# A graph attention layer on one core: TensorE's 48 heads as a straight program in place of two nested loops

**Profile.** The page is one execution under the profiler, slowest core; times in us unless marked ns, Lnnn a source line. Parts: engine busy times, 40 slices in busy tenths (PEclk is TensorE's granted clock), DMA queues, the critical chain, the costliest instruction groups (busy, mean ns, idle before and its releaser), DMA issues. The chain is left out here.

```text
span 2637.7 us, 88246 instructions
## 1 busy us (share of the span) xinstructions
PE 2460.6 (93%) x39896; PEld 2313.8 (88%) x39896; DVE 2304.5 (87%) x2225; ACT 2177.1 (83%) x2611; POOL 2.9 (0%) x18
## 2 busy tenths in 40 slices
PE   5899899999999999989999989999899999999997
PEld 2444599999999999989999989999899999999997
DVE  5576799898899898898899898998998899989887
ACT  1288898898888898888889788889889889889885
POOL 0000000000000000000000000000000000000000
PEclk9999999999999999999999989999999999999998
DMA  6678764445655446665456564456564455332210
GB/s 192 190 224 271 255 211 165 169 141 198 230 201 179 159 161 210 212 209 187 140 177 216 175 233 164 139 179 220 173 238 156 146 197 196 130 127 84 90 59 34
DMA packets 261105, 463.93 MB, mean 176 GB/s; under 512 B 14664, under 2 KB 186696, under 8 KB 242248
## 3 DMA queue, kind: packets, MB, share of 16 engines
q1 hardware_dynamic: 260688, 457.55, 51.1%
HBM read 387.71 MB, written 69.80 MB: 173 GB/s over the span
## 5 line engine op out<-in xcount | busy, mean ns | idle before, releaser
L1098 PE MATMUL ps<-shared 128*128 128x130 f16 x36864 | 2167.6, 222 | 119.0 <-issue 79.4
L1098 PEld LDWEIGHTS ps<-shared 128*128 128x128 fp8e4 x36864 | 2143.9, 98 | 125.8 <-issue 125.6
L478 ACT ACTIVATE shared<-s1b,n 128x1024 int8<-128x1024 f32 x864 | 916.6, 1137 | 23.0 <-PE ps L1098 23.0
L478 ACT ACTIVATE shared<-z,n 128x1024 int8<-128x1024 f32 x864 | 915.2, 1137 | 18.3 <-PE ps L1098 18.3
L745 DVE TENSOR_TENSOR shared<-shared,adjt 128x2048 int32<-128x2048 int32 x288 | 658.8, 2287 | 155.9 <-ACT shared L478 155.5
L753 DVE TENSOR_TENSOR shared<-shared,adjt 128x2048 int32<-128x2048 int32 x288 | 657.9, 2284 | 0.0
L733 DVE TENSOR_SCALAR shared<-s1b,sc 128x1024 int8<-128x1024 f32 x288 | 203.1, 747 | 51.1 <-PE ps L1098 51.1
L474 ACT CAST z<-ps 128x512 int32<-128x512 f32 x120 | 69.7, 581 | 204.8 <-PE ps L1006 204.7
L733 DVE TENSOR_SCALAR shared<-z,sc 128x1024 int8<-128x1024 f32 x288 | 203.0, 747 | 0.0
L641 DVE TENSOR_SCALAR adj_f<-adj_in 128x2048 uint8<-128x2048 int32 x144 | 175.7, 1220 | 13.6 <-PE ps L1006 12.8
L1070 PE MATMUL ps<-shared 128*128 128x512 f32 x384 | 168.8, 596 | 0.0
(11 more groups left out here) (104 smaller groups left out, 639.0 us busy)
## 6 DMA issues: line engine op xcount, KB each, us to landing
shared<-v_scratch SPq DMA_DIRECT2D x144, 1040.0 KB, 7.7
adj_in<-in_adj_dram SPq DMA_DIRECT2D x144, 1024.0 KB, 7.7
adjt_scratch<-z SPq DMA_DIRECT2D x120, 256.0 KB, 6.9
adjt<-adjt_scratch SPq DMA_DIRECT2D x30, 1024.0 KB, 9.1
v_scratch<-z SPq DMA_DIRECT2D x12, 1040.0 KB, 6.2
z<-in_x_dram SPq DMA_DIRECT2D x48, 256.0 KB, 3.0
s1b<-negs_scratch SPq DMA_DIRECT2D x24, 512.0 KB, 6.5
z<-negs_scratch SPq DMA_DIRECT2D x24, 512.0 KB, 7.8
```

The source lines that it names most:

```text
L478: return act.activation(cmp_i8[s % 3][:, c * IB:(c + 1) * IB], s1b[n % 2], ACT.Sign, bias=n2[:, h, s * SEG + c:s * SEG + c + 1])
L1098: return pe.matmul(ps[:, r // PER_BANK, at:at + REG], m[:, c * IB + t * P:c * IB + (t + 1) * P], V[hp][:, s * SEG + c, sg], start=first, s ...
```

**Timings so far.**

| | us |
|---|---|
| median of 3 runs | 2634.32 (2628.94 to 2643.45) |
| the profiled execution | 2639.51 |
| its span, first to last instruction | 2637.7 |
| PE busy | 2460.6 (93%) |
| DVE busy | 2304.5 (87%) |
| ACT busy | 2177.1 (83%) |

**Computes.**

```python
h      = einsum('ni,hif->hnf', x, W)               # x 6144x512, W 8x512x64
s1, s2 = (h * a1).sum(-1), (h * a2).sum(-1)        # one number per head and node each
scores = leaky_relu(s1[:, :, None] + s2[:, None, :], 0.2)
att    = softmax(where(adj[None] > 0, scores, -9e15), axis=-1)
out    = einsum('hnm,hmf->hnf', att, h)            # side by side: 6144x512
return layernorm(x + elu(out))
```

**Modification.** PE's three loops become one Python loop over the 48 heads, so that its program holds every head. `head` takes the head's number, and every semaphore count it waits for is a constant. The increments of `passed_pe` go. `turn_unit` stands where it stood, with the same unit numbers. No other engine's program changes.

```diff
             def turn_unit(g, parity):
...
-                if not isinstance(g, int) or g >= 2:
+                if g >= 2:
                     pe.wait_ge(adj_evac, g - 1)
-                pe.sem_inc(passed_pe, 1)
...
-            def head(b, h2, hp, produce):
-                n = b * NH + h2 * 2 + hp
+            def head(n):
+                hp = n % 2
...
-                        pe.wait_ge(v_loaded[hp][s // 2], (b * (NH // 2) + h2) * 16 + 16)
+                        pe.wait_ge(v_loaded[hp][s // 2], n // 2 * 16 + 16)
                     if s == 0:
                         pe.wait_ge(evac_a, n + 1)
-                    pe.sem_inc(passed_pe, 1)
...
                     i.then_inc(seg_used, 1)
-                    if produce and s % 2 == 0:
-                        turn_unit(b * UNITS + h2 * (2 * UPH) + UNITS + UPH * hp + s // 2, (UPH * hp + s // 2) % 2)
-
-            with pe.Fori(0, NB - 1) as b:
-                with pe.Fori(0, NH // 2) as h2:
-                    for hp in range(2):
-                        head(b, h2, hp, True)
-            with pe.Fori(0, NH // 2) as h2:
-                for hp in range(2):
-                    head(NB - 1, h2, hp, False)
+                    g = UNITS + n * UPH + s // 2
+                    if s % 2 == 0 and g < NB * UNITS:
+                        turn_unit(g, g % 2)
+
+            for n in range(NHEADS):
+                head(n)
```

More of the change, by code:

```diff
@@ L254, in bass_gat @@
         flag_set = sem("flag_set")
-        passed_pe = sem("passed_pe")
         g_first_out = sem("g_first_out")
```

**Predicted.** PE was taken as the bound, losing time at 22 backward branches, with DVE and ACT close behind. Gains of 73.4, 19.7 and 13.8 us, together 106.9, gave 2532.6 for the profiled execution, 2528 against the median; own range 2517 to 2545, widened to 2512 to 2566.

**Outcome.** Run time went down by 3.8%.

| | before | after |
|---|---|---|
| median, us | 2633.7 (4 runs, 2628.9 to 2643.5) | 2535.4 (4 runs, 2533.1 to 2538.2) |
| the profiled execution | 2639.5 | 2533.1 |
| its span | 2637.7 | 2531.2 |
| mean granted clock of PE, of 1 | 0.975 | 0.989 |

The ratio is 0.962, with an interval of 0.959 to 0.965. That is 98 us by the medians and 106 by the two profiled executions.

The account below looks back on a forecast made before the run.

Parts of the forecast that it names:

- The branches and their echo: PE's 22 backward branches between heads: each a hole of 3.6 us plus 1.60 us of slower matmuls, about 5.0 in all.
- The feeders' pace: In plain heads DVE and ACT set the pace: 43.3 + 1.9 = 45.2 us a head, against PE's own 44.7.
- the loop that was named as its cause: ACT's exponential waits 1.6 us for DVE's division, and DVE then waits 1.9 us for ACT's compares; it stays.
- The block's first two heads: With DVE's statistics and normalisation as well, these two heads were to fall from 103.06 to 97.9 us.
- The sum for the heads: Gains of 73.4 us in blocks 2 to 5, 19.7 in block 1 and 13.8 in block 6: together 106.9.
- The level: Total time: 2532.6 us for the profiled execution, 2528 us against the median.
- its two terms: The range 2517 to 2545 came from 0.3 us either way in 40 plain heads and 2 in four block starts.
- The instructions around the waits: PE's register arithmetic and passed_pe increments: worth nothing under queued matmuls, perhaps 1 us at the first loop's entry.
- PE's waits for DVE: PE's waits for the join and the XOR were to rise from 29 us by 5 to 20, mostly at block starts.
- The pace of today's second head (46.3): Rival: DVE and ACT keep 46.3 us a head because their 1.2 us of waits stay; 2562 us, 18%.
- PE alone sets the pace: Rival: PE sets the pace everywhere, each hole and echo gained whole; 2520, perhaps 2513 us, 14%.
- The slower one: Rival: fetching the long straight program can't be hidden; 2702 us at 0.5 us a fetch, 2%.

Follow-up runs that it names:

- near jumps: Changed kernel plus a two-pass loop over one semaphore increment behind every second head, 24 short jumps back: 2537.4 us.
- loops of 8 heads: Kernels with 8 heads per loop body: four far jumps between blocks, 2551.8 us; or three between a block's first and second head, 2539.9 us.
- division experiment: Straight program with DVE's division of the previous head moved ahead of the unit's cast in a head's third segment: 2517.3 us; same move in the old loops: 2619.5 us.
- increments alone: Straight program with passed_pe increments put back: everywhere 2543.5 us, in the heads' segments only 2542.3 us, at the turned units only 2537.7 us.
- a loop of 8 heads with its jump well placed: Loop body shifted by one head, its three far jumps between a block's first and second head, where PE waits for DVE's join anyway: 2539.9 us.
- another program: Straight program with all passed_pe increments put back at their old places: 2543.5 us, first head at 312.2 us.

**Why the prediction was right, and which step was off.**

**The branches and their echo: right.** No hole is left between pairs, the "issue" time of the heads is 3.3 us, the first groups take 7.49 us, and the clock rose from 0.975 to 0.989. The near jumps and the loops of 8 heads show that the cost goes with far jumps, and the packet inside every far branch that the jump waits for a fetch. The Trainium skill ("Advanced Engine Details and Errata", section Control Flow Timing) puts a compare-and-branch at about 108 ns. That lies between the 76 ns of the near branches that fall through here and the 208 to 244 ns of those that jump; a far jump is 3.6 us. The Trainium skill ("Runtime: NRT & Kernel Launch", section Instruction fetch mechanics) says that a jump out of the stream fetched so far waits for the fetch of its target. The traces agree, with a packet inside each far branch and 2.1 to 3 packets more a jump.

**The feeders' pace: right, by 0.15 us a head too low.** 45.2 was forecast, heads take 45.2 and 45.5 in turn. The division experiment shows the loop that was named as its cause. The block's first two heads take 97.98 us for 97.9 forecast, and the third 46.62 for 46.7.

**The sum for the heads: 6 us too much.** By the windows, block 1 gained 382.9 - 365.7 = 17.2 for 19.7: by the starts of their first groups its first two heads took 47.4 and 46.2 us, where 46.8 and 45.2 stood in the sum, and the others have the 0.15 each. Blocks 2 to 5 gained (1555.8 - (2154.90 - 669.14)) = 70.0 for 73.4, nearly all of it the 0.15 us a head. The last block gained 370.2 - 356.6 = 13.6 for 13.8. Together 100.8 for 106.9.

**The level: some 6 us of luck.** The forecast for the profiled execution was 2532.6 and that execution took 2533.1, but some 6 us of that agreement are chance: the heads gained 6.1 less than forecast, and the first head started 6.0 earlier (303.4 for 309.4), in a stage that the change hardly touches. Against the medians the forecast of 2528 was 7 us low, about the 6 of the heads: the medians differ by 98 us, near the heads' 100.8 and not the 106 of the two profiled executions. The range of 2517 to 2545 is also narrower than its two terms make it, as 0.3 us in 40 heads and 2 in four block starts add up to 20 us either way.

**The instructions around the waits: forecast as nothing, and not fully sized.** They were costed at zero under the cover of the queue, with at most 1 us at the loop's entry. The increments alone show 0 to 2.5 us in the heads, and 2 to 8 us by the medians. How much of that they cost in the kernel before, beside the branches, was not separated.

**PE's waits for DVE: a step that missed.** Those for the join and the XOR were to rise from 29 us by 5 to 20. They rose by 4, from 29.3 to 33.4, and all of the rise is the join's (19.6 to 27.2); those for the XOR fell from 9.7 to 6.2.

**The rivals.** The pace of today's second head (46.3) did not come: ACT's waits for units fell by 95 us, as PE is sooner. PE alone sets the pace only with the division moved, and in the last block. The slower one did not come either: the straight program's 315 packets leave no wait of more than 0.2 us under "issue" at the main matmuls behind the first head, so they are fetched in time.

**What to carry to other kernels.**

Where an engine's idle time ends with "issue" and repeats at a fixed place, look at the sequencer's own rows: a loop whose body is thousands of instructions long pays a fetch at each jump back (3.1 to 4.1 us here), and on PE the slow clock behind it as well (1.6 us here). Loops over one instruction (2 us for 24 jumps here) and far jumps at a place where the engine waits anyway cost little, so a program need not be written out whole: a loop of 8 heads with its jump well placed kept all but 4.5 us. When the bound engine gets faster, work out the pace of those behind it from a stretch that nothing held up, and look there for the next wait: here moving one division gave another 18.5 us.

**What was not expected of the hardware.**

A far jump can leave a second hole, here 1.07 to 1.20 us, 27 matmuls behind the first, and a packet lands ahead of its end as one does ahead of the branch's. After one and the same wait of 1.92 us PE's next 128 matmuls took 7.49 us in one place and 9.10 in another, at a granted clock of 1.00 and 0.81. And the first stage, which no edit but the increments touches, ended between 303.4 and 306.2 us in two executions of one program, and at 312.2 in another program: differences of a few us between kernels are read from the stretch that was edited, not from the total.
